# Weighing the vertices of twelve frames in one GpSimd operation instead of three

## What was changed

The constant that says in how many operations a step is weighed goes from 3 to 1. Each operation then covers 12 frames (128 x 900) instead of 4 (128 x 300). The semaphore is still raised by the step's last operation, which is now its only one.

```diff
-PARTS = 3
+PARTS = 1
```

## The computation

```python
def _layer(x, A, W, b, g, be, m, v, relu):
    x = jnp.einsum('btvc,co->btvo', x, W)
    x = jnp.einsum('uv,btvo->btuo', A, x)
    x = x + b
    x = (x - m) * (g * jax.lax.rsqrt(v + EPS)) + be
    return jax.nn.relu(x) if relu else x
x = _layer(x, A, W0, b0, g0, be0, m0, v0, relu=True)
x = _layer(x, A, W1, b1, g1, be1, m1, v1, relu=True)
x = _layer(x, A, W2, b2, g2, be2, m2, v2, relu=False)
h = x.mean(axis=2)
...
```

## Baseline

| what | before |
|---|---|
| median of 3 runs (lowest to highest) | 871.44 us (870.57 to 874.88) |
| profiled execution: time, span | 872.3 us, 870.2 us |
| PE busy | 830.2 us (95%) |
| VectorE (DVE) busy | 660.9 us (76%) |
| ScalarE (ACT) busy | 572.6 us (66%) |
| GpSimd (POOL) busy | 481.1 us (55%), 721 instructions |

### One profiled run, no edit

How to read it: one execution, slowest core, us unless ns; L and a number is a source line. 1 busy time by engine, 2 the same in 40 slices (tenths; PEclk the granted TensorE clock), 3 DMA queues, 4 the chain that set the end, 5 groups by cost and what they waited for, 6 DMA issues and landing times.

```text
span 870.2 us, 17248 instructions
## 1 busy us (share of the span) xinstructions
PE 830.2 (95%) x6592; PEld 780.0 (90%) x6592; DVE 660.9 (76%) x1125; ACT 572.6 (66%) x944; POOL 481.1 (55%) x721
## 2 busy tenths in 40 slices
PE   4999999999999999999989999999989999999987
PEld 2999999998899998899889999899989998898886
DVE  5578778779878777878797787787877877776565
ACT  2567767786767777776767667777777767654633
POOL 3365565566956575457655575466755745454132
PEclk9999999999999999999999999999999999999999
DMA  3300000100101001001010010000100100000000
GB/s 103 138 13 22 15 7 22 22 9 15 21 3 23 18 7 24 11 13 24 1 23 12 12 23 8 17 17 7 23 11 14 23 1 14 1 4 4 8 4 10
DMA packets 25294, 16.21 MB, mean 19 GB/s; under 512 B 22290, under 2 KB 23940, under 8 KB 24970
## 3 DMA queue, kind: packets, MB, share of 16 engines
q1 hardware_dynamic: 25226, 15.29, 7.1%
HBM read 11.91 MB, written 3.38 MB: 18 GB/s over the span
## 4 chain that ended last, share of the span: by engine, by line
PE 81%; DVE 10%; ACT 4%; POOL 2%; issue 2%; DMA 1%; SPq 0%; POOLq 0%; DVEq 0%
PE ps L492 38%; PE ps L478 8%; PE ps L501 7%; PE ps L503 7%; PE ps L502 7%; PE ps L852 3%; PE ps L835 2%; PE ps L836 1%; DVE buf_r L1321 1%; DVE buf L1346 1%; PE ps L467 1%; POOL buf L1107 1%; PE ps L615 1%; PE ps L636 1%; PE ps L667 1%
## 5 line engine op out<-in xcount | busy, mean ns | idle before, releaser
L1107 POOL TENSOR_TENSOR buf<-buf,mean_a 128x300 f32<-128x300 f32 x510 | 382.7, 779 | 302.5 <-ACT buf L897 296.5
L492 PE MATMUL ps<-gcn_sb,buf 113*128 113x150 f32 x2736 | 392.3, 295 | 5.5 <-DVE buf_r L1321 4.7
L492 PEld LDWEIGHTS ps<-gcn_sb,buf 113*128 113x128 f32 x2736 | 362.4, 191 | 7.1 <-DVE buf_r L1321 5.8
L887 ACT ACTIVATE buf_r<-ps 128x450 fp32r<-128x450 f32 x342 | 186.1, 547 | 120.8 <-PE ps L492 120.8
L1321 DVE TENSOR_TENSOR buf_r<-ps,buf_r 128x450 fp32r<-128x450 f32 x342 | 210.2, 624 | 53.0 <-ACT buf_r L887 51.7
L897 ACT ACTIVATE buf<-ps,c,bn_t 128x900 f32<-128x900 f32 x171 | 188.4, 1101 | 85.0 <-PE ps L503 84.7
L1326 DVE TENSOR_SCALAR buf<-ps 113x512 f32<-113x512 f32 x171 | 117.8, 689 | 97.2 <-PE ps L478 95.8
L1346 DVE TENSOR_REDUCE buf<-buf 128x12 f32<-128x900 f32 (+1 forms) x171 | 184.7, 1080 | 7.7 <-POOL buf L1107 7.6
L501 PE MATMUL ps<-buf_r,w1g_h 128*128 128x450 f32 x342 | 142.8, 418 | 0.7 <-ACT buf L897 0.7
L503 PE MATMUL ps<-buf_r,w1g_l 128*128 128x450 f32 x342 | 125.4, 367 | 0.0
L502 PE MATMUL ps<-buf_r,w1g_h 128*128 128x450 f32 x342 | 125.1, 366 | 0.0
(11 more groups left out here) (178 smaller groups left out, 648.3 us busy)
## 6 DMA issues: line engine op xcount, KB each, us to landing
gx_rows<-gx_parts SPq DMA_DIRECT2D x22, 126.6 KB, 3.7
buf_g<-gx_rows SPq DMA_DIRECT2D x43, 63.3 KB
moe_sb<-moe SPq DMA_DIRECT2D x1, 2064.0 KB, 12.3
x_tile<-x SPq DMA_DIRECT2D x22, 84.4 KB, 3.6
buf_g<-gx_rows SPq DMA_DIRECT2D x43, 42.2 KB
tail_sb<-tail SPq DMA_DIRECT2D x1, 1269.5 KB, 7.7
buf_g<-gx_rows SPq DMA_DIRECT2D x43, 21.1 KB
gcn_sb<-gcn SPq DMA_DIRECT2D x1, 586.0 KB, 4.0
```

Source lines behind the costliest of these rows:

```text
L492: mm = pe.matmul(g_ps[:, v, at:at + 2 * V], h1[:, par, b, :], g("mix", BR)[:, b % 2 * 2 * V:(b % 2 + 1) * 2 * V], start=(k == 0), stop=(k ...
L887: act.activation(gh[:, par, v * HALF:(v + 1) * HALF], g_ps[:, v, :], ACT.Copy).then_inc(g_high, 1)
L1107: a = pool.tensor_tensor(split(h2w[:, par, :], SF)[:, cols, :], split(h2[:, par, :], SF)[:, cols, :], mean_a[:].rearrange("p (a v) -> p a ...
```

## A guess before measuring

The prediction took the kernel to be bound by TensorE, 81% of the chain that ended last. 871.4 us less 1.1 us of weighing on the path was rounded to 870.6 us for the shifted order, range 868.0 to 873.5.

## On the chip

Change in run time: +0.67%.

The changed kernel took 877.79 us in the median of 7 executions (874.75 to 879.86), against 871.44 us (870.26 to 874.88). The ratio is 1.0067, 95% interval 1.0044 to 1.0091: it is slower by about 5.8 us by this ratio (the medians differ by 6.35 us). In the second set of executions, with the same kernel, 878.0 us stood against 872.21 us, a ratio of 1.0067 again (1.0049 to 1.0085; the medians differ by 5.8 us).

The account below looks back on a forecast made before the run.

Parts of the forecast that it names:

- The size of the new operation: GpSimd's weighing: 900 elements in one piece estimated at 1,960 ns from the 195 ns and 779 ns operations.
- GpSimd's weighing falls from 382.7 to some 335 us: GpSimd's busy time for weighing: a step saves about 0.28 us at most, an eighth, by removing two of three operations.
- an eighth of the weighing's share of the chain: Weighing line on the chain that ended last, some 9 us: an eighth of it, about 1.1 us, would be saved.
- the 0.3 us added to it: Rounding of 871.4 - 1.1 to 870.6 us, for what the shifted order may give back.
- the overlap with VectorE put at nothing: VectorE beside GpSimd's weighing: its reduction took the same 1.08 us, so neither gain nor loss was expected there.
- The way to the other side: Long GpSimd operation slows VectorE beside it: a tenth more on 87 us, ending at 880 us; slower by over 0.5%: 0.07.

## Afterwards

### Why the prediction was wrong

The forecast was 870.6 us, 0.8 us below the time before; the change cost about 5.8 us (871.44 to 877.79 us in the first set, 872.21 to 878.0 us in the second, a ratio of 1.0067 in both).

The main cause is that GpSimd's longer operation holds up VectorE. A VectorE operation with two inputs in SBUF that comes while GpSimd is weighing waits until that GpSimd operation ends. With three operations of 0.77 us it got in at the next boundary; with one of 1.94 us it waited for all of it. A square of 128x256 values that takes 0.41 us undisturbed took 0.86 us before the change and 2.03 us after it, and ended 0.28 us behind the weighing; VectorE's busy time rose from 660.9 to 666.5 us with the same 1,125 instructions. Only a few of these waits count, those in steps where VectorE then brings TensorE its input late: five of 171 steps made 4.3 us of a lag of 4.8 us between two profiled executions. With three operations put back in 8 of the 170 steps that GpSimd weighs, chosen where the changed kernel fell behind, and one in all others, the kernel took 873.84 us against 872.19 us for the kernel before.

Point by point:

- The size of the new operation was right. It was worked out as 1,960 ns from the rows of 128x4 and 128x300 elements and measured 1,958 ns. That GpSimd's weighing falls from 382.7 to some 335 us was right too (332.9 us).
- That an eighth of the weighing's share of the chain, 1.1 us, comes off the time failed: nothing of it is seen. Step by step the changed kernel gains nothing lasting on the kernel before, but for the place where the latter runs at half clock, and with one operation in the first 40 steps alone, where a quarter of it would be due, the kernel took 872.43 us against 872.21 us. The sum itself, 871.4 - 1.1, is 870.3; the 0.3 us added to it rest on no row.
- The step that failed and turned the forecast over, the overlap with VectorE put at nothing: VectorE's reduction takes the same 1.08 us beside the weighing, "so neither a gain nor a loss on that side shows". One operation was taken for all. The reduction reads one tensor of SBUF, and operations of that kind do keep their length beside a weighing. The operations with two tensors of SBUF do not (0.41 us became 2.03 us), and the trace of the kernel before already had them: its square took 0.86 us at 400 us beside a weighing and 0.42 us at 405 us without one, and its mean was 512 ns.
- The way to the other side was named, a long GpSimd operation that slows VectorE's work beside it, and priced at 880 us by a tenth more on 87 us of VectorE's chain. The direction was the right one, but not all of VectorE's work is slowed by a share: the reduction keeps its 1.08 us, and a few operations are held whole. That 880 us came near 877.8 us was luck, since the tenth was chosen and not read from a row; it got a chance of 0.07.

That it is the length of the operation and not the earlier end of the weighing, or the total work, was shown with three operations of 10, 1 and 1 frames. GpSimd's weighing then takes 383.9 us, against 382.7 us before the change, and the kernel took 880.36 us against 872.21 us. TensorE's granted clock is not the main cause either: among executions with the same mean granted clock, 0.989, the changed kernel took 877.03 to 878.84 us and the kernel before 872.21 to 873.31 us. A smaller share may still come from it: in the changed kernel a stretch of 1.2 GHz stands at 199 us and none at 454 us, in the kernel before the other way round, and whether the longer operation moved it stays open.

### What to carry to other kernels

Where GpSimd works beside VectorE, look at VectorE's operations with two inputs in SBUF and compare the longest duration of one shape with its shortest (here 2.03 us with 0.41 us): in this trace the difference is a wait that is booked as work. The length of a single GpSimd operation is then a cost of its own, apart from GpSimd's total; cutting an operation into pieces buys boundaries at which VectorE gets in (here three pieces at 2.24 us a step against one at 1.94 us), and cutting further need not pay: six pieces took 872.53 us against 872.21 us with three, and GpSimd's share of the chain that ended last rose from 2% to 4%. A GpSimd that is idle half of the time can still set the pace for others, and a saving on it has to be asked what it holds while it runs.

### What the runs showed of the hardware

- The hold goes both ways. An operation of 128x900 on GpSimd took 1,943 ns in the median and up to 2,506 ns; one of 128x300 took 772 ns and up to 1,315 ns, and the three of a step took 2.41 us instead of 2.24 us when the square had got in between. Beside the longest ran a VectorE operation with two inputs in SBUF (L1472, 0.68 us from 371.59 us). Columns: shortest, median, longest in ns, first and last start; the kernel before, then the changed one.

```profile
L1107 POOL TENSOR_TENSOR buf<-buf,mean_a x510: 761/772/1315, 31.7 to 750.5; 128x300 f32<-128x300 f32 x170
...
L1107 POOL TENSOR_TENSOR buf<-buf,mean_a x170: 1929/1943/2506, 31.5 to 753.5; 128x900 f32<-128x900 f32 x170
```

- Size is no protection. A VectorE operation of 128x32 elements, 0.19 us undisturbed, took 1.74 us.
- A conversion with one input of 96x225 elements in SBUF waited too: 0.87 us in the changed kernel, 0.27 us undisturbed. It ended 0.14 us behind a GpSimd operation (L1133).

```profile
228.48 1.07 POOL L1133 TENSOR_TENSOR w_l<-moe_sb,w_h 128x340 fp32r<-128x340 f32 x1
228.82 0.87 DVE L1254 CAST gx_parts<-gx_rest 96x225 bf16<-96x225 f32 x1
```

The Trainium skill (SBUF — State Buffer, "Who interferes with whom") states that a copy or cast on VectorE can enter a mode that reads through both ports and so contends with GpSimd, and that a reduction never does on this chip. Both agree with the rows: the cast waited, and the reduction of 128x900 took 1,080 or 1,081 ns in the mean in every kernel.
- Back-to-back operations on GpSimd overlap: three with a median of 772 ns took 2.24 us, not 2.32. So cutting twelve frames into three costs 0.3 us and not twice the 195 ns of a small operation.
